# Layer 1's token work on raw bf16 tokens with centred weights, and sums for its layernorms by VectorE and GpSimd

**Profiler page.** One profiled execution on the slowest core, in us unless ns is written; L12 is line 12 of the kernel. 1 busy time (PEld: TensorE's weight loads), 2 busy tenths in 40 slices (PEclk: granted clock), 3 DMA queues, 4 the chain that ended last, 5 costly groups with the idle time before them and its releaser, 6 DMA issues.

```text
span 6070.3 us, 82551 instructions; the slowest of 8 cores (6012.0 to 6070.3 us)
## 1 busy us (share of the span) xinstructions
PE 5669.0 (93%) x25573; PEld 2507.1 (41%) x25573; DVE 3258.2 (54%) x5166; ACT 1107.4 (18%) x1687; POOL 452.8 (7%) x600
## 2 busy tenths in 40 slices
PE   5999999999999999989999999989999999999955
PEld 2434444444444444434444444434443444444421
DVE  5656555556564565656565465636345444442165
ACT  3202020212020221112020121202212112210111
POOL 0000000000000000000000000001021021001011
PEclk8999999999999999999999999999999999999966
DMA  6897868698989677799788667773453454445411
GB/s 144 167 221 170 216 124 219 129 250 190 228 199 265 193 193 216 192 231 187 219 181 268 200 191 212 183 259 120 127 187 115 128 179 139 141 134 186 152 39 52
DMA packets 311508, 1084.62 MB, mean 179 GB/s; under 512 B 31312, under 2 KB 56528, under 8 KB 282064
## 3 DMA queue, kind: packets, MB, share of 16 engines
q0 software_dynamic: 64336, 243.50, 23.8%
q1 hardware_dynamic: 138752, 462.51, 23.7%
q10 hardware_dynamic: 108000, 373.32, 19.0%
HBM read 1075.22 MB, written 272.76 MB: 222 GB/s over the span
## 4 chain that ended last, share of the span: by engine, by line
PE 83%; DMA 8%; DVE 4%; issue 2%; ACT 1%; POOL 1%; ACTq 0%; DVEq 0%; POOLq 0%
PE ps L613 35%; PE ps L654 16%; PE ps L706 7%; PE ps L730 7%; PE ps L712 7%; DMA BIG<-xs 2%; DMA BIG<-res_in 2%; DMA BIG<-xb 2%; PE ps L684 2%; PE ps L671 2%; DMA xb<-BIG 1%; DVE BIG L1662 1%; PE ps L884 1%; PE ps L839 1%; DMA xs<-BIG 1%
## 5 line engine op out<-in xcount | busy, mean ns | idle before, releaser
L613 PE MATMUL ps<-BIG 128*128 128x512 bf16 x10752 | 2356.1, 381 | 35.1 <-DVE BIG L1381 24.1
L613 PEld LDWEIGHTS ps<-BIG 128*128 128x128 bf16 x10752 | 1055.1, 98 | 1322.9 <-issue 69.2
L654 PE MATMUL ps<-BIG 128*128 128x512 bf16 x5376 | 1187.2, 381 | 57.3 <-DVE BIG L1541 27.1
L654 PEld LDWEIGHTS ps<-BIG 128*128 128x128 bf16 x5376 | 520.6, 98 | 721.9 <-issue 121.7
L1427 DVE TENSOR_TENSOR BIG<-ps,BIG 128x512 f32<-128x512 f32 x576 | 392.9, 689 | 757.0 <-PE ps L613 390.3
L1541 DVE SCALAR_TENSOR_TENSOR BIG<-ps,BIG 128x512 f32<-128x512 f32 x672 | 464.3, 691 | 483.3 <-PE ps L654 437.0
L1010 ACT ACTIVATE BIG<-ps 128x512 f32<-128x512 f32 x576 | 343.0, 596 | 2028.3 <-PE ps L613 2000.8
L706 PE MATMUL ps<-BIG 128*128 128x512 bf16 x2048 | 476.0, 387 | 0.0
L712 PE MATMUL ps<-BIG 128*128 128x512 bf16 x2048 | 462.9, 379 | 0.0
L730 PE MATMUL ps<-BIG 128*128 128x512 bf16 x2048 | 450.2, 380 | 0.0
L1613 DVE TENSOR_TENSOR BIG<-BIG,ps 128x512 bf16<-128x512 f32 x128 | 87.9, 686 | 568.3 <-PE ps L712 525.8
(11 more groups left out here) (186 smaller groups left out, 3719.7 us busy)
## 6 DMA issues: line engine op xcount, KB each, us to landing
BIG<-wgu_b SPq DMA_DIRECT2D x448, 512.0 KB, 4.1
xs<-BIG ACTq DMA_DIRECT2D x112, 1024.0 KB, 9.6
BIG<-xs ACTq DMA_DIRECT2D x104, 1024.0 KB, 12.7
BIG<-wgu POOLq DMA_DIRECT2D x192, 512.0 KB, 8.4
BIG<-wdn_b SPq DMA_DIRECT2D x190, 512.0 KB, 4.0
wgu_b<-BIG SPq DMA_DIRECT2D x128, 512.0 KB, 7.3
BIG<-xs ACTq DMA_DIRECT2D x128, 512.0 KB, 8.1
BIG<-wdn POOLq DMA_DIRECT2D x121, 512.0 KB, 13.0
```

What stands on the lines that cost most here:

```text
L613: mm = t.matmul(ps[:], w[:, k * 128:(k + 1) * 128], self.bf(form, k), start=(begins and k == 0), stop=(k == 7), skip_group_check=True)
L654: mm = t.matmul(ps[:], w[:, k * 128:(k + 1) * 128], self.hf(form, k), start=(begins and k == 0), stop=(k == 7), skip_group_check=True)
```

**Timings so far.**

| | before |
|---|---|
| time of the profiled execution | 6,071.4 us |
| its span, slowest core | 6,070.3 us (cores 6,012.0 to 6,070.3) |
| median of 4 timed runs | 6,214.4 us (6,076.5 to 6,387.4) |
| TensorE matmul busy | 5,669.0 us, 93% |
| VectorE busy | 3,258.2 us, 54% |
| ScalarE busy | 1,107.4 us, 18% |
| GpSimd busy | 452.8 us, 7% |
| granted TensorE clock, slowest core | 0.964 of full |
| TensorE's share of the chain that ended last | 83% |

**Task.**

```python
def _layernorm(x, axis=-1, eps=1e-5):
    m = jnp.mean(x, axis=axis, keepdims=True)
    v = jnp.var(x, axis=axis, keepdims=True)
    return (x - m) / jnp.sqrt(v + eps)

def _L1_ffn_ref(x, select_weight, select_mean_diff, imp_center, imp_slope, lora_update, lora_degen, bias_w, debias_w):
    x_diff = x[:, None, :, :] - select_mean_diff[None, :, None, :]      # 8 candidates n
    x_diff = x_diff / jnp.linalg.norm(x_diff, axis=3, keepdims=True)
    score = (jnp.einsum('nds,bntd->bnts', select_weight, x_diff) ** 2).sum(axis=-1)
    gate = jax.nn.sigmoid(imp_slope[None, :, None] * (score - imp_center[None, :, None]))
    sel_scale = gate.max(axis=1)[..., None]
    sel_idx = gate.argmax(axis=1)
    ...
    mod_x = jnp.einsum('btdh,btd->bth', upd, x - debias)
    degen_up = jnp.einsum('btdh,bth->btd', dgn, mod_x)
    return (1.0 - sel_scale) * x + sel_scale * (bias + degen_up)

def _L1_attn_ref(hidden_states, W_in_x, W_in_z, ...):
    x = hidden_states @ W_in_x.T          # 2048 -> 512
    z = hidden_states @ W_in_z.T          # 2048 -> 512
    ...                                   # conv, silu, projections, scan over the tokens
    return y @ W_out.T                    # 512 -> 2048

    # x: (8, 2048 tokens, 2048)
    x = x + 0.5 * _L0_ffn_ref(_layernorm(x), ...)
    x = x + _L0_attn_ref(_layernorm(x), ...)
    x = x + 0.5 * _L0_ffn_ref(_layernorm(x), ...)
    x = x + 0.5 * _L1_ffn_ref(_layernorm(x), ...)
    x = x + _L1_attn_ref(_layernorm(x), ...)
    x = x + 0.5 * _L1_ffn_ref(_layernorm(x), ...)
```

**Patch.**

- The task list of a unit has no normalisation. Each tile is copied to bf16 and squared by ScalarE (`act_block`), GpSimd adds up the squares and VectorE the tokens (`pool_block`, `dve_s1`), 15 additions of 128x512 each, and 4 or 8 matmuls of one column sum them over the partitions (`pe_stat`).
- The weights of the selection and of the two input projections have their mean over the features subtracted on the chip, once, in the steps of unit 0 (`dve_wsum`, `dve_wsub`), from f32 in memory. The projections run on raw bf16 tokens; the reciprocal deviation is multiplied onto their results (`xc`, `zt`).
- The selection has tokens on partitions: the tokens are the stationary operand, and 64 matmuls of 137 columns replace 16 + 16 of 512. A column of ones gives the tokens' sum. Some 30 small VectorE operations follow.
- The update is x * factor, made by VectorE for even tiles and by GpSimd for odd ones, and then one VectorE addition from PSUM; before, it was a product and an addition on VectorE and an addition on GpSimd. The mean's part enters as one more row of the 73-row product.
- Unit 1 starts at step 66 of the background, before at 72; unit 0 at 0 and its sums two tiles a step, before at 4 and four tiles.

```diff
         def layer1(u, start, X, XB, ready, free, dps, nxt):
-            ln(f"4.{u}", start, X, XB, ready, free, dps, 4)
-            T_.append(Task("f", 0, 8, F=2 * u, X=X, XB=XB, L=L[f"4.{u}"]))
-            ln(f"5.{u}", 0, X, XB, fadd(2 * u), [(self.s_q, 2 * u + 1)], 4, 4)
-            T_.append(Task("a", 0, 13, U=u, X=X, XB=XB, L=L[f"5.{u}"]))
-            ln(f"6.{u}", 0, X, XB, aadd(u), [(self.s_zp, 4 * u + 4)], 4, 4)
-            T_.append(Task("f", 0, 8, F=2 * u + 1, X=X, XB=XB, L=L[f"6.{u}"]))
-            T_.append(Task("out", 0, 1, F=2 * u + 1, X=X, u=u, nxt=nxt))
-
-        T_.append(Task("con", 0, 2))
-        layer1(0, 4, P, 0, lambda d: (self.s_xp[0][d // 4], 48), [], 4, 1)
-        layer1(1, 72, P, 0, reload(1), [(self.s_q, 2)], 4, 3)
+            of = {"X": X, "XB": XB, "u": u}
+            T_.append(Task("sum", start, 16 // dps, L=3 * u, ready=ready, free=free, dps=dps,
+                           **of))
+            T_.append(Task("f", 0, 12, F=2 * u, L=3 * u, **of))
+            T_.append(Task("a", 0, 17, U=u, L=3 * u + 1, **of))
+            T_.append(Task("f", 0, 11, F=2 * u + 1, L=3 * u + 2, **of))
+            T_.append(Task("out", 0, 1, F=2 * u + 1, nxt=nxt, **of))
...
+        T_.append(Task("con", 2, 5))
+        layer1(0, 0, P, 0, lambda d: (self.s_xp[0][d // 4], 48), [], 2, 1)
+        layer1(1, 66, P, 0, reload(1), [(self.s_au, 2)], 4, 3)
...
-    def pe_lns(self, task):
-        t, p = self.t, task.p
-        L, XB = p["L"], self.XB[p["XB"]]
-        yield
-        b4 = self.bank(4, self.s_vt, NLN + L + 1)
-        b5 = self.bank(5, self.s_vt, NLN + L + 1)
-        for d in range(16):
-            i = 16 * L + d
-            t.wait_ge(self.s_xb, NLP + i + 1)
-            t.matmul(b4[:], self.ONES[:], XB[:, d * TC:(d + 1) * TC],
-                     start=(d == 0), stop=(d == 15))
-            t.wait_ge(self.s_sq, NLP + i + 1)
-            t.matmul(b5[:], self.ONES[:], self.SQ[:, (i % 4) * TC:(i % 4 + 1) * TC],
-                     start=(d == 0), stop=(d == 15)).then_inc(self.s_lst, 1)
-            if d % p["dps"] == p["dps"] - 1 and d < 15:
-                yield
...
+    def pe_stat(self, L, sem, val):
+
+        t = self.t
+        b6 = self.bank(6, sem, val)
+        t.wait_ge(self.s_s2, 15 * L + 15)
+        for i in range(4):
+            mm = t.matmul(b6[:, i:i + 1], self.S2[:, i * 128:(i + 1) * 128], self.ONEF[:, 0:1],
+                          start=True, stop=True)
+        if L % 3 == 1:
+            t.wait_ge(self.s_s1, 15 * (L // 3) + 15)
+            for i in range(4):
+                mm = t.matmul(b6[:, 4 + i:5 + i], self.S1[:, i * 128:(i + 1) * 128],
+                              self.ONEF[:, 0:1], start=True, stop=True)
+        mm.then_inc(self.s_lst, 1)
...
     def pe_f(self, task):
         t, p = self.t, task.p
         F, L, XB = p["F"], p["L"], self.XB[p["XB"]]
-        w = self.w_pe()
-        b4 = self.bank(4, self.s_mm, F + 1)
-        for k in range(NK):
-            t.wait_ge(self.s_xn, NLP + 16 * L + k + 1)
-            mm = t.matmul(b4[:], w[:, k * 128:(k + 1) * 128], XB[:, k * TC:(k + 1) * TC],
-                          start=(k == 0), stop=(k == NK - 1))
-        mm.then_inc(self.s_au, 1)
-        b5 = self.bank(5, self.s_den, F + 1)
-        for k in range(NK):
-            mm = t.matmul(b5[0:8, :], self.MUDB[:, k * 16:k * 16 + 8],
-                          XB[:, k * TC:(k + 1) * TC], start=(k == 0), stop=(k == NK - 1))
-        mm.then_inc(self.s_q, 1)
-        yield
-        t.wait_ge(self.s_v2, F + 1)
-        b6 = self.bank(6, self.s_sco, F + 1)
-        t.matmul(b6[0:8, :], self.ESUM, self.V2, start=True, stop=True).then_inc(self.s_num, 1)
-        yield
-        t.wait_ge(self.s_g, F + 1)
-        b7 = self.bank(7, self.s_sel, 6 * F + 2)
-        for i in range(4):
-            mm = t.transpose(b7[:, i * 8:(i + 1) * 8], self.GG[:, i * 128:(i + 1) * 128],
-                             self.ID[0:8, 0:8])
-        mm.then_inc(self.s_tr, 1)
-        yield
-        t.wait_ge(self.s_fx, 2 * F + 2)
-        b5 = self.bank(5, self.s_mm, F + 1)
-        for i in range(4):
-            mm = t.matmul(b5[:, i * 128:(i + 1) * 128], self.FX[:, i * 128:(i + 1) * 128],
-                          self.ID[:], start=True, stop=True)
-        mm.then_inc(self.s_ex, 1)
-        t.wait_ge(self.s_cd, F + 1)
-        b6 = self.bank(6, self.s_cbs, F + 1)
-        t.matmul(b6[:], self.ONEF[:], self.CD, start=True, stop=True).then_inc(self.s_cb, 1)
-        for e in range(4):
-            yield
+        for e in range(2):
+            if F == 0:
+                self.pe_wcen(8 + e)
             w = self.w_pe()
             if e == 0:
-                t.wait_ge(self.s_mz, F + 1)
-                t.wait_ge(self.s_mm, F + 1)
+                banks = [self.bank(4 + c, self.s_sel, SEL * F + 13) for c in range(2)]
+            for k in range(8 * e, 8 * e + 8):
+                t.wait_ge(self.s_xb, NLP + 16 * L + k + 1)
+                for i in range(4):
+                    c = i % 2 * CW
+                    mm = t.matmul(banks[i // 2][:, c:c + CW],
+                                  XB[:, k * TC + i * 128:k * TC + (i + 1) * 128],
+                                  w[:, (k - 8 * e) * CW:(k - 8 * e + 1) * CW],
+                                  start=(k == 0 and i % 2 == 0), stop=(k == NK - 1),
+                                  skip_group_check=True)
+            if e == 1:
+                mm.then_inc(self.s_au, 1)
+            yield
+        self.pe_stat(L, self.s_sel, SEL * F + 4)
+        yield
+        if F == 0:
+            self.pe_wcen(11)
+        yield
+        yield
+        if F == 0:
+            self.pe_wcen(13)
+        t.wait_ge(self.s_sel, SEL * F + 29)
+        b7 = self.bank(7, self.s_cbs, F + 1)
+        t.matmul(b7[:], self.ONEF[:], self.CD, start=True, stop=True).then_inc(self.s_cb, 1)
+        t.wait_ge(self.s_sel, SEL * F + 32)
+        b6 = self.bank(6, self.s_mm, F + 1)
+        for i in range(4):
+            mm = t.transpose(b6[0:73, i * 128:(i + 1) * 128], self.G[:, i], self.ID[:])
+        mm.then_inc(self.s_tr, 1)
...
+        def proj(b, sem, val, made):
+            w = self.w_pe()
+            ps = self.bank(4 + b, sem, val)
+            for k in range(NK):
+                t.wait_ge(self.s_xb, NLP + 16 * L + k + 1)
+                mm = t.matmul(ps[:], w[:, k * 128:(k + 1) * 128], XB[:, k * TC:(k + 1) * TC],
+                              start=(k == 0), stop=(k == NK - 1))
+            mm.then_inc(made, 1)
+
+        self.pe_stat(L, self.s_ar, 5 * U + 3)
+        yield
...
+    def act_block(self, L, X, XB, d, ready):
+
+        s = self.s
+        s.wait_ge(*ready)
+        x = X[:, d * TC:(d + 1) * TC]
+        s.activation(XB[:, d * TC:(d + 1) * TC], x, AF.Copy).then_inc(self.s_xb, 1)
+        i = 16 * L + d
+        if i >= 4:
+            s.wait_ge(self.s_s2, self.squared(i - 4))
+        s.activation(self.SQF[d % 4], x, AF.Square).then_inc(self.s_sq, 1)
...
-    def dve_sub(self, L, X, d):
-        if d > 1:
-            self.v.wait_ge(self.s_xn, NLP + 16 * L + d - 1)
-        self.v.tensor_tensor(self.TM[:, (d % 2) * TC:(d % 2 + 1) * TC], X[:, d * TC:(d + 1) * TC],
-                             self.MT[:], OP.subtract).then_inc(self.s_tmp, 1)
...
+    def dve_wsum(self, w):
+        v = self.v
+        n = w - 1
+        v.wait_ge(self.s_w32[n % 2], 16 * (n // 2 + 1 + (n % 2 == 0)))
+        v.wait_ge(self.s_wcm, w)
+        v.tensor_reduce(self.WSUM[:, 0:128], self.W32[n % 2].rearrange("p (k c) -> p c k", k=16),
+                        AX, OP.add).then_inc(self.s_wsum, 1)
+
+    def dve_wsub(self, w):
+
+        v = self.v
+        v.wait_ge(self.s_wcm, w + 1)
+        if w > 0:
+            v.wait_ge(self.s_wcs, 16 * w)
+        c = 136 if w == 0 else 128
+        out = self.WSB[:, :, 0:136] if w == 0 else self.WCB.rearrange("p (k c) -> p k c", k=16)
+        x = self.WSEL if w == 0 else self.W32[(w - 1) % 2].rearrange("p (k c) -> p k c", k=16)
+        v.scalar_tensor_tensor(out, self.ps[7][:, 0:c].unsqueeze(1).to_broadcast([128, 16, c]),
+                               -1.0 / D, x, OP.mult, OP.add).then_inc(self.s_cen, 1)
...
+        for e in range(-1, 4):
+            wcen(7 + e)
+            if e < 3:
+                for d in range(4 * e + 4, 4 * e + 8, 2):
+                    x = X[:, d * TC:(d + 1) * TC]
+                    v.wait_ge(self.s_cbs, F + 1)
+                    v.tensor_tensor(x, x, self.FB, OP.mult).then_inc(self.s_xfd, 1)
+            if e >= 0:
+                for d in range(4 * e, 4 * e + 4):
+                    i = 16 * F + d
+                    x = X[:, d * TC:(d + 1) * TC]
+                    v.wait_ge(self.s_xfp if d % 2 else self.s_xfd, 8 * F + d // 2 + 1)
+                    v.wait_ge(self.s_fo, i + 1)
+                    v.tensor_tensor(x, self.ps[4 + d % 4][:], x, OP.add).then_inc(self.s_fadd, 1)
+                if F % 2 == 0:
+                    for d in range(4 * e, 4 * e + 4):
```

(195 more changed lines are left out.)

544 lines of the change are left out of this document (296 added, 248 removed).

**Predicted.** TensorE was taken to bound layer 1's first three units, and waits for VectorE's and GpSimd's chains most of the tail; 6,071 - 63 + 15 - 74 = 5,949 us, range 5,890 to 6,025 us.

**After the run.** The edit saved 2.8% of the run time.

| | before | after |
|---|---|---|
| time relative to before | 1 | 0.9718 (95% interval 0.9674 to 0.9761) |
| timed runs | 6,073 to 6,121 us | 5,914 to 5,922 us |
| TensorE busy, the two passes (core 7) | 1,675.7 us | 1,609.7 us |
| the two passes, first to last FFN matmul (core 7) | 1,752.7 us | 1,700.2 us |
| the tail behind them (core 7) | 284.0 us | 197.8 us |

The change is faster by 2.8%. In many executions of either kernel one or both dies ran at a lower clock; all times in this document leave those dies out, and the profile after the change is read from cores 5 and 7, since cores 0 to 3 were so affected in it.

A forecast was written before the change was run, and what follows sets the result against it.

The forecast's parts named there:

- The main mechanism: Layer 1: TensorE sheds statistics matmuls between FFN matmuls (63 us); the tail sheds three VectorE normalisations (66 us).
- layer 0: Ahead of the passes: the prediction has no term for it, neither gain nor loss.
- the selection's matmuls: Layer 1's units: 64 matmuls of 137 columns for 32 of 512, claimed to stay even.
- the causes of TensorE's idle time: First three units: 41 us of idle time changes its causes, 15 us net loss, through GpSimd's sums.
- The passes: First three units of layer 1, between FFN matmuls: 63 us given back, 15 us lost to idle time.
- The 15 us of idle time: First three units: net loss from GpSimd's 15 sums per layernorm at 1.65 us, holding up ScalarE's squares, then the FFN.
- The tail: Fourth unit, alone at the end: 66 - 11 - 10 + 9, plus 20 us for statistics, gains 74 us.
- The normalisations with their statistics and waits: Tail: 96 VectorE operations of 0.69 us go (66 us), plus 20 us for statistics matmuls and their waits.
- The first update: Tail: its adds become GpSimd's 8 products and 15 sums, 37 us, before 26; 11 us lost.
- The sums behind the scan block: Tail: the sums behind the attention take about 10 us more.
- The second update: Tail: the last update gains 9 us.
- The rival: FFN: GpSimd's 180 sums (297 us) all in the path, end near 6,230 us; slower by over 2%: chance 0.06.

**Why the prediction was nearly right.**

The forecast was 5,949 us, from 6,071 us, with a range of 5,890 to 6,025 us. The runs took 5,914 to 5,922 us: inside the range, and 0.9718 of the time before. The gain was larger than the 122 us forecast. The main mechanism was right in both places where the prediction looked for it. Three of its steps were not: layer 0, which it took as unchanged, the selection's matmuls, which it took as even, and the causes of TensorE's idle time.

**Main cause of the gain.** Layer 1 no longer sends tokens through a normalisation before its matmuls. Three token units of layer 1 run between the FFN's matmuls in the last two FFN passes, where TensorE is busy over 94% of the time. There the value is TensorE's: the 288 matmuls that summed tokens and squares are gone. With only such matmuls put back in the changed kernel, the two passes grew from 1,700.2 to 1,753.9 us. The fourth unit runs alone behind them, in what is called the tail here. There the value is VectorE's: three times 32 operations of 0.69 us on which the matmuls waited. With only these operations, and with them their wait for the layernorm's sums, put back, the tail grew from 197.8 to 268.5 us, of the 284.0 us of before.

**The passes** were forecast to gain 63 us of TensorE's work and to lose 15 us to new idle time, 48 us net, and became 52.5 us shorter. TensorE's busy time fell by 66.0 us and its idle time grew by 13.5 us. That both sizes came so near the forecast is in part luck. The 63 us were for the removed statistics matmuls alone, and with these put back the busy time rose by 60.6 us. But the selection, counted as even, fell from 48.4 to 25.1 us, since 64 matmuls of 137 columns have about half the columns of 32 of 512, and the projections fell from 91.7 to 84.5 us; against that stand 13.5 us of one-column sums and 19.0 us of work done once for the constants and centred weights (1.5 us before), none of which the forecast counted. The 15 us of idle time were put down to GpSimd's sums of squares. TensorE waited for these directly for 8.6 us; 20.9 us were a wait for VectorE's sums over the weights to be centred and 8.7 us one for a load, both paid once and both left out of the forecast, while 16.8 us of waits for the normalisation went. The forecast also read the idle time of before, 41 us, from 1,340 us of the passes; over the whole of them it was 77.0 us.

Put back or cut one at a time, the statistics matmuls are worth 54 us in the passes, VectorE's normalising operations 20 us, and GpSimd's sums of squares (cut to 8 columns) take 19 us. 54 + 20 - 19 = 55, near the 52.5 us measured. This is no proof that nothing else counts: the shorter selection and the centring of the weights were not isolated, and their terms seem to cancel.

**The tail** was forecast to gain 74 us and gained 86.2. The normalisations with their statistics and waits were put at 66 + 20 = 86 us, and the three phases that held them brought 80.0. The first update was put at 11 us longer and was 8.8 us longer. The sums behind the scan block were put at 10 us more, at GpSimd's 1.65 us an addition; GpSimd added at 1.4 us there, with VectorE working on PSUM beside it, part of this ran beside the selection's matmuls, and TensorE waited 5.4 us. The second update was put at 9 us and gained 9.2 us. The output's last transfer, 6.2 us sooner behind the last addition, was not in the sum. Not all of the tail's gain is accounted for by experiments: the normalising operations are worth 71 us and the statistics matmuls 8 us, GpSimd's sums take 20 us, and that makes 59 of 86 us. The other 27 us must lie in what was not put back, such as the selection with tokens on partitions, the update shared by two engines with one VectorE addition a tile, and VectorE's casts to bf16, which ScalarE now makes; which of them it is stays open.

**The term that was missing** is layer 0. The change takes eight 1 MB weight casts, f32 to bf16 from memory to memory, out of layer 0, and replaces them by loads in the passes. The prediction took layer 0 as unchanged. With the casts alone put back, the mean span of the cores grew from 5,896.6 to 5,918.5 us, all of it before the passes; over the kernels run, with and without, the casts are worth 12 to 22 us. Together 52 (passes) + 86 (tail) + 12 to 22 make 150 to 160 us of the 161.6 us by which the mean span fell.

**The rival**, GpSimd's 180 sums (297 us) all on the path and an end near 6,230 us, did not come true, but part of its mechanism is real: 39 us of the changed kernel's time go when the sums are cut. In the passes GpSimd held TensorE directly for 8.6 us only; 7.6 us more came through VectorE, whose additions of the update TensorE waited for. VectorE's operations with both inputs in SBUF took 1.42 and 1.45 us in the mean beside GpSimd and 0.69 us alone, and with GpSimd's sums cut the token sums fell to 0.81 us.

The Trainium skill, in "SBUF — State Buffer", section "SBUF: two separate sides", says that VectorE and GpSimd share a port pair, that a VectorE operation with two SBUF inputs contends with a GpSimd operation that reads SBUF, and that the one which starts first holds the pair for the whole instruction. This case agrees on who contends: the additions with one input in PSUM stayed at 0.68 us beside a busy GpSimd, those with two in SBUF took 1.45 us. Whether it is a lock or a share, these durations do not tell.

**What to carry to other kernels.**

Price work that is removed by the engine that bounds the stage it is in: the same layernorm was worth TensorE's matmuls where an FFN ran around it, and VectorE's serial operations where it ran alone. Moving a scale behind a matmul, with weights centred beforehand, paid most here where nothing else filled TensorE: by the put-backs 71 + 8 = 79 us for the one unit of the tail, against 54 + 20 = 74 us for three units in the passes. Count every group of matmuls that changes its shape, by its columns, and the work that is done once: here such terms cancelled, and the forecast looked better than it was. Look through the diff for transfers as well: casts that were gone from a stage with a DMA share of 0.8 gave time back in a stage whose code was otherwise not touched, and elementwise work given to GpSimd is to be priced with what it does to VectorE's operations on SBUF.

**What the runs showed of the hardware.**

- A VectorE addition of 128x512 f32 with both inputs in SBUF took 0.69 us alone and 1.45 us in the mean beside GpSimd's additions (four in 6.55 us where GpSimd worked all along); with one input in PSUM 0.68 us in either case. GpSimd's addition took 1.27 us alone and 19.66/14 = 1.4 us a piece, with the gaps between, beside VectorE's work on PSUM; its product took 1.61 us in the mean beside VectorE's on SBUF.
- TensorE with 128x128 stationary tokens and 137 moving columns advanced by 25.1/384 = 0.065 us a matmul, against 0.22 us for 512 columns: short matmuls cost about in proportion to their columns here.
- Eight casts of 1 MB from memory to memory, 18.7 us to landing in the median, lengthened the run by 12 to 22 us in a stage where TensorE was busy over 90%. The loss stood not where they ran but behind them, where the casts that they had displaced in GpSimd's queue ran: TensorE was busy 180 to 190 us of 200 us there, against 195 to 197 us.
